# A two-layer decoder on one core: other planned durations and leanings for the list scheduler, and one more wait on GpSimd

**Trace summary.** The page is one execution under the profiler, slowest core; times in us unless marked ns, Lnnn a source line. Parts: engine busy times, 40 slices in busy tenths (PEclk is TensorE's granted clock), DMA queues, the critical chain, the costliest instruction groups (busy, mean ns, idle before and its releaser), DMA issues.

```text
span 943.1 us, 17002 instructions
## 1 busy us (share of the span) xinstructions
PE 825.2 (87%) x6194; PEld 543.0 (58%) x6194; DVE 717.5 (76%) x1704; ACT 575.4 (61%) x1180; POOL 439.3 (47%) x453
## 2 busy tenths in 40 slices
PE   1699997999999978789987999898999998877998
PEld 0445564655877732467863445565677774335776
DVE  3877876987787589787778788678878757979763
ACT  0348866886657553456643879596855756444672
POOL 4346554764553225553333566456655420555420
PEclk9889998999999999899986999998999999999998
DMA  7610000000000000000000000000000000000000
GB/s 102 145 34 1 1 2 1 2 1 2 1 1 1 1 1 0 1 1 1 7 18 0 1 2 1 1 2 1 2 2 1 1 1 1 0 1 1 2 7 17
DMA packets 30733, 8.69 MB, mean 9 GB/s; under 512 B 20451, under 2 KB 30267, under 8 KB 30651
## 3 DMA queue, kind: packets, MB, share of 16 engines
q1 hardware_dynamic: 25904, 7.23, 3.7%
q10 hardware_dynamic: 4747, 0.37, 0.4%
HBM read 6.55 MB, written 1.05 MB: 8 GB/s over the span
## 4 chain that ended last, share of the span: by engine, by line
PE 50%; DVE 29%; ACT 9%; issue 7%; POOL 4%; SPq 1%; DMA 0%; DVEq 0%; POOLq 0%; ACTq 0%
PE psum L800 7%; PE psum L808 6%; PE psum L951 5%; PE psum L970 4%; DVE nmax L1524 4%; PE psum L939 4%; ACT room_p L1270 4%; DVE scratch L1704 3%; DVE sm L1699 3%; PE psum L977 3%; PE psum L821 3%; DVE wide_k L1621 2%; DVE stat L1651 2%; DVE sm L1708 2%; PE psum L785 2%
## 5 line engine op out<-in xcount | busy, mean ns | idle before, releaser
L1920 POOL TENSOR_TENSOR room_p<-room_p,rrec 128x1024 f32<-128x1024 f32 (+3 forms) x128 | 159.4, 1253 | 101.8 <-DVE rrec L1528 101.3
L1270 ACT ACTIVATE room_p<-psum,nmax 128x512 f32<-128x512 f32 x256 | 173.4, 705 | 14.5 <-DVE nmax L1524 14.3
L1524 DVE TENSOR_REDUCE nmax<-psum 128x2 f32<-128x1024 f32 x128 | 153.9, 1209 | 25.5 <-PE psum L800 25.5
L1961 POOL TENSOR_TENSOR rstd<-var_eps,minus_half 128x2 f32<-128x2 f32 x96 | 67.5, 703 | 179.4 <-DVE var_eps L1662 166.5
L1979 POOL TENSOR_TENSOR scratch<-scratch,sm 128x616 f32<-128x616 f32 x64 | 78.1, 1229 | 104.2 <-DVE sm L1710 104.2
L800 PE MATMUL psum<-wide_k,wide_q 32*128 32x512 f32 x512 | 106.8, 644 | 16.2 <-DVE scratch L1540 8.1
L808 PEld LDWEIGHTS psum<-ident,room_p 128*128 128x128 f32 x640 | 70.3, 143 | 47.1 <-issue 30.8
L808 PE MATMUL psum<-ident,room_p 128*128 128x128 f32 x640 | 86.4, 282 | 2.8 <-DVE room_p L1540 2.6
L970 PE MATMUL psum<-wide_k,wide_q 128*128 128x308 f32 x256 | 80.2, 445 | 4.6 <-ACT wide_q L1466 2.2
L1400 ACT ACTIVATE wide_v<-psum 77x1024 f32<-77x1024 f32 x64 | 64.0, 1012 | 28.8 <-PE psum L977 28.6
L977 PE MATMUL psum<-ident,scratch 128*77 128x128 f32 x512 | 68.1, 277 | 8.0 <-POOL scratch L1979 5.0
(11 more groups left out here) (259 smaller groups left out, 1686.9 us busy)
## 6 DMA issues: line engine op xcount, KB each, us to landing
x_in<-in_x_dram SPq DMA_DIRECT2D x8, 128.0 KB, 2.3
li_a<-in_L_xattn_a_li_w_dram SPq DMA_DIRECT2D x4, 256.0 KB, 4.4
out_dram<-x SPq DMA_DIRECT2D x8, 128.0 KB, 1.8
wq_a<-in_L_xattn_a_wq_dram SPq DMA_DIRECT2D x2, 256.0 KB, 3.6
wo_a<-in_L_xattn_a_li_w_dram SPq DMA_DIRECT2D x2, 256.0 KB, 4.0
wide_o<-in_L_ffn_w_dram SPq DMA_DIRECT2D x2, 256.0 KB, 4.1
moe_w<-in_L_ffn_w_dram SPq DMA_DIRECT2D x2, 256.0 KB
wk_a<-in_L_xattn_a_wk_dram SPq DMA_DIRECT2D x1, 256.0 KB, 4.9
```

The source lines that it names most:

```text
L1270: ins = A(p_ring[:, n % P_RING, g, :], ps[:, k, :], ACT.Exp, bias=nmax[b][:, n % 2, g:g + 1], accum_out=rsum[b][:, n % 2, g:g + 1])
L1524: V.tensor_reduce(nmax[b][:, n % 2, 2 * p:2 * p + 2], ps, AX_X, ALU.max, negate=True).then_inc(*by("row_max", n, p))
L1920: G.tensor_tensor(part_p, part_p, last(rrec[b][:, n % 2, 2 * p:2 * p + 2], T - (n % NT) * P), ALU.mult).then_inc(*by("p_scaled", n, p))
L1961: return G.tensor_tensor(dst, src, minus_half[0:src.shape[0], :].to_broadcast([src.shape[0], n]), ALU.pow).then_inc(*by(*tell))
```

**Timings so far.**

| what | before |
|---|---|
| median of three runs | 947.87 us (945.84 to 950.16) |
| profiled execution | 944.86 us, span 943.1 us |
| granted TensorE clock, mean | 0.962 |
| TensorE matmul busy | 825.2 us (87%), 6194 instructions |
| VectorE busy | 717.5 us (76%), 1704 instructions |
| ScalarE busy | 575.4 us (61%), 1180 instructions |
| GpSimd busy | 439.3 us (47%), 453 instructions |
| chain that ended last | TensorE 50%, VectorE 29%, ScalarE 9%, issue 7%, GpSimd 4% |

**Task.**

```python
x = x + _L0_attn_ref(_layernorm(x), ...)            # shift, gate, exp, scan over tokens
x = x + _L0_xattn_ref(_layernorm(x), ctx_512, ...)  # a1: self attention, 16 heads x 32, + MLP 512
                                                    # a2: cross attention on ctx,        + MLP 512
x = x + _L0_ffn_ref(_layernorm(x), ...)             # relu MLP with rounding to small floats
x = x + _L1_attn_ref(_layernorm(x), ...)            # gla: gated linear attention, 16 heads x 8
x = x + _L1_xattn_ref(_layernorm(x), ctx_512, ctx_512, ...)  # xa: cross attention, 16 heads x 8
x = x + _L1_ffn_ref(_layernorm(x), ...)             # 8 experts, the top 2 per token
```

```python
qh = (q @ Wq + bq).reshape(B, LQ, 16, 8).transpose(0, 2, 1, 3)
kh = (k @ Wk + bk).reshape(B, LKV, 16, 8).transpose(0, 2, 1, 3)
vh = (v @ Wv + bv).reshape(B, LKV, 16, 8).transpose(0, 2, 1, 3)
attn = softmax(einsum('bhqd,bhkd->bhqk', qh, kh) / sqrt(8), axis=-1)
out = einsum('bhqk,bhkd->bhqd', attn, vh)
```

**Modification.** The 178 entries of `PLAN` and nearly as many of `LEAN` get other numbers, and one wait is added on GpSimd. The code of the parts, their number, shapes and data types stay. A few of the entries:

```diff
 PLAN = {
...
-    "a1_k.dve": 0.97, "a1_k.pe": 1.26, "a1_mlp.dve": 0.99, "a1_mlp.pe": 1.81, "a1_mlp.pool": 0.54,
...
-    "moe_norm.pe": 0.22, "moe_out.dve": 0.39, "moe_out.pe": 7.16, "moe_rnorm.pool": 0.51,
...
+    "a1_hid.pe": 0.77, "a1_k.dve": 0.76, "a1_k.pe": 2.53, "a1_mlp.dve": 1.91, "a1_mlp.pe": 2.78,
...
+    "gla.c.dve": 1.85, "gla.g.pe": 3.72, "gla.q.pool": 1.73, "gla.s.pe": 1.4, "gla.u.dve": 0.83,
...
+    "moe_norm.act": 0.48, "moe_norm.dve": 0.72, "moe_norm.pe": 0.42, "moe_out.dve": 0.18, "moe_out.pe": 2.91,
...
 }
...
 LEAN = {
...
-    "xa.s.pe": -0.78, "xa.t.pe": -0.84, "xa.v.pe": -0.58, "xa.x.act": -0.18, "xa_norm.act": 0.52,
...
+    "xa.r.dve": -0.47, "xa.s.pe": -0.4, "xa.t.pe": -0.38, "xa.v.pe": -1, "xa.x.act": 0.57,
...
 }
...
                         G.tensor_tensor(qs_ring(b, s)[:, n, :], st_ring(b, s)[:, n, :], q_fm[b], ALU.mult).then_inc(*by("q_applied", s, n))
                         yield "gla", "q", s, n
+                pool.wait_ge(*at("q_applied", G_PAIRS - 1, 1))
                 spread_keys("xa")
                 yield "keys_xa"
```

More of the change, by code:

```diff
@@ L49 @@
 PLAN = {
[13 rows of a table removed]
[L63 to L77, removed]
@@ L83 @@
-    "xa.x.act": 0.88, "xa_norm.act": 0.17, "xa_norm.dve": 0.34, "xa_norm.pe": 0.08, "xa_out.dve": 0.64,
-    "xa_out.pe": 1.08, "xa_out.pool": 0.24, "xa_q.act": 0.48, "xa_q.pe": 0.79, "y_a1.pool": 0.9,
-    "y_a2.pool": 0.24, "y_b1.pool": 0.69, "y_b2.pool": 2.67, "y_xa.pool": 1.26,
[13 rows of a table added]
+    "ck_xa.pe": 0.67, "ck_xa.pool": 0.66, "ctx_norm.act": 0.19, "ctx_norm.dve": 0.07, "ctx_norm.pe": 0.09,
+    "ctx_stats.dve": 0.56, "ctx_stats.pool": 0.77, "ffn.dve": 2.82, "ffn.pe": 0.4, "ffn.pool": 0.73,
+    "ffn_hid.act": 0.48, "ffn_hid.pe": 0.69, "ffn_norm.act": 0.11, "ffn_norm.dve": 0.32, "ffn_norm.pe": 0.2,
@@ new lines @@
+    "gla.c.dve": 1.85, "gla.g.pe": 3.72, "gla.q.pool": 1.73, "gla.s.pe": 1.4, "gla.u.dve": 0.83,
+    "gla_exp.act": 2.29, "gla_in.act": 0.37, "gla_in.dve": 1.55, "gla_in.pe": 2.41, "gla_log.act": 1.78,
+    "gla_log.dve": 1.39, "gla_norm.act": 0.39, "gla_norm.dve": 0.45, "gla_norm.pe": 0.4, "gla_out.dve": 2.4,
+    "gla_out.pe": 0.29, "gla_out.pool": 0.46, "gla_ready.dve": 0.79, "gla_rms.act": 1.2, "gla_rms.dve": 1.41,
+    "gla_rms.pe": 1.09, "gla_soft.act": 1.88, "gla_sq.act": 1.39, "gla_sq.dve": 1.36, "gla_sq.pe": 3.17,
@@ new lines @@
+    "gla_sum.act": 0.35, "in_norm.act": 0.33, "in_norm.dve": 0.56, "in_norm.pe": 0.71, "in_stats.dve": 1.03,
+    "in_stats.pool": 1, "keys_a2.pool": 1.2, "keys_xa.pool": 4.54, "ln1_norm.dve": 2.61, "ln1_norm.pool": 0.3,
+    "ln1_pre.dve": 0.89, "ln2_norm.dve": 1.57, "ln2_norm.pool": 0.98, "ln2_pre.dve": 0.57, "mix_kv.act": 1.76,
+    "mix_kv.pe": 1.18, "mix_norm.act": 0.73, "mix_norm.dve": 0.51, "mix_norm.pe": 0.25, "mix_scan.dve": 1.94,
+    "mixed.dve": 1.42, "mixed.pe": 0.55, "mixed.pool": 0.57, "moe_gates.dve": 0.49, "moe_gates_fm.act": 0.39,
@@ new lines @@
+    "moe_gates_fm.pe": 0.46, "moe_hid.act": 0.82, "moe_hid.pe": 0.56, "moe_mix.dve": 0.46, "moe_mix.pe": 1.2,
+    "moe_norm.act": 0.48, "moe_norm.dve": 0.72, "moe_norm.pe": 0.42, "moe_out.dve": 0.18, "moe_out.pe": 2.91,
+    "moe_rnorm.pool": 1.04, "moe_route.pe": 0.34, "moe_top.act": 0.23, "moe_top.dve": 0.62, "prep.act": 0.14,
+    "prep.dve": 0.86, "prep.pool": 3.24, "prep_c.dve": 0.1, "prep_w.act": 0.99, "prep_w.pe": 1.65,
+    "shift.dve": 1.77, "shift.pe": 1.54, "shift.pool": 0.66, "ungated.pool": 0.53, "xa.e.act": 1.09,
@@ L86 @@
+    "xa.m.dve": 1.33, "xa.o.act": 0.68, "xa.p.pool": 1.09, "xa.r.dve": 1.52, "xa.s.pe": 1.83, "xa.t.pe": 0.61,
+    "xa.v.pe": 0.45, "xa.x.act": 1.02, "xa_norm.act": 0.45, "xa_norm.dve": 0.4, "xa_norm.pe": 0.08,
+    "xa_out.dve": 1.9, "xa_out.pe": 3.17, "xa_out.pool": 0.55, "xa_q.act": 0.63, "xa_q.pe": 0.43,
+    "y_a1.pool": 1.23, "y_a2.pool": 0.68, "y_b1.pool": 0.77, "y_b2.pool": 2.69, "y_xa.pool": 0.24,
 }
 LEAN = {
[13 rows of a table removed]
-    "ck_xa.pe": -0.11, "ck_xa.pool": -0.93, "ctx_norm.act": 0.99, "ctx_norm.dve": -0.92, "ctx_norm.pe": -0.7,
@@ L103 @@
[L103 to L117, removed]
@@ L118 @@
-    "moe_rnorm.pool": 0.34, "moe_route.pe": -0.38, "moe_top.act": -0.33, "moe_top.dve": -0.63,
-    "prep.act": 0.34, "prep.dve": 0.43, "prep.pool": -0.19, "prep_c.dve": 0.94, "prep_w.act": 0.49,
-    "prep_w.pe": -0.75, "shift.dve": -0.2, "shift.pe": -0.48, "shift.pool": 0.02, "ungated.pool": 0.27,
-    "xa.e.act": 0.36, "xa.m.dve": 0.15, "xa.o.act": 0.15, "xa.p.pool": -0.66, "xa.r.dve": -0.64,
-    "xa.s.pe": -0.78, "xa.t.pe": -0.84, "xa.v.pe": -0.58, "xa.x.act": -0.18, "xa_norm.act": 0.52,
-    "xa_norm.dve": -1, "xa_norm.pe": 0.38, "xa_out.dve": 0.6, "xa_out.pe": 0.52, "xa_out.pool": -1,
@@ L124 @@
-    "xa_q.act": -0.63, "xa_q.pe": -0.57, "y_a1.pool": 0.83, "y_a2.pool": -0.61, "y_b1.pool": 0.4,
-    "y_b2.pool": -0.23, "y_xa.pool": 0.8,
[13 rows of a table added]
+    "ck_a2.act": 0.33, "ck_a2.pe": -0.29, "ck_xa.act": -0.02, "ck_xa.pe": -0.02, "ck_xa.pool": -0.23,
+    "ctx_norm.act": -0.21, "ctx_norm.dve": 0.25, "ctx_norm.pe": -0.21, "ctx_stats.dve": -0.23,
+    "ctx_stats.pool": 0.28, "ffn.dve": 0.08, "ffn.pe": -0.5, "ffn.pool": 0.14, "ffn_hid.act": 0.15,
+    "ffn_hid.pe": 0.28, "ffn_norm.act": -0.98, "ffn_norm.dve": -0.85, "ffn_norm.pe": 0.31, "gla.c.dve": 0.12,
@@ new lines @@
+    "gla.g.pe": 0.73, "gla.q.pool": 0.69, "gla.s.pe": 0.53, "gla.u.dve": 0.95, "gla_exp.act": -0.57,
+    "gla_in.act": 0.28, "gla_in.dve": 0.05, "gla_in.pe": -0.73, "gla_log.act": -0.03, "gla_log.dve": 0.62,
+    "gla_norm.act": -0.45, "gla_norm.dve": -0.15, "gla_norm.pe": 0.46, "gla_out.dve": 0.05,
+    "gla_out.pe": -0.24, "gla_out.pool": -0.4, "gla_rms.act": 1, "gla_rms.dve": 1, "gla_rms.pe": 0.56,
+    "gla_sq.act": 0.13, "gla_sq.dve": 0.34, "gla_sq.pe": -0.13, "gla_sum.act": 0.81, "in_norm.act": 0.44,
@@ new lines @@
+    "in_norm.dve": 0.42, "in_norm.pe": 0.84, "in_stats.dve": 0.76, "in_stats.pool": -0.34,
+    "keys_a2.pool": 0.08, "keys_xa.pool": 0.14, "ln1_norm.dve": -1, "ln1_norm.pool": -0.42,
+    "ln1_pre.dve": -0.24, "ln2_norm.dve": -0.86, "ln2_norm.pool": 0.46, "ln2_pre.dve": -0.1, "mix_kv.act": -1,
+    "mix_kv.pe": 0.66, "mix_norm.act": 0.36, "mix_norm.dve": 0.28, "mix_norm.pe": 0.36, "mix_scan.dve": 1,
+    "mixed.dve": 0.48, "mixed.pe": -1, "mixed.pool": -1, "moe_gates.dve": 0.48, "moe_gates_fm.act": -0.32,
@@ new lines @@
+    "moe_gates_fm.pe": -0.58, "moe_hid.act": 0.08, "moe_hid.pe": -0.17, "moe_mix.dve": 0.91,
+    "moe_mix.pe": 0.08, "moe_norm.act": 0.55, "moe_norm.dve": 0.9, "moe_norm.pe": -0.25, "moe_out.dve": 0.74,
+    "moe_out.pe": -0.52, "moe_rnorm.pool": 0.69, "moe_route.pe": -0.4, "moe_top.act": -0.39,
+    "moe_top.dve": 0.56, "prep.act": 0.6, "prep.dve": -0.8, "prep.pool": -0.25, "prep_c.dve": -1,
+    "prep_w.act": -0.76, "prep_w.pe": -0.42, "shift.dve": 0.67, "shift.pe": -0.47, "shift.pool": 0.81,
@@ L126 @@
+    "ungated.pool": 0.83, "xa.e.act": -0.17, "xa.m.dve": 0.07, "xa.o.act": -0.37, "xa.p.pool": -0.37,
+    "xa.r.dve": -0.47, "xa.s.pe": -0.4, "xa.t.pe": -0.38, "xa.v.pe": -1, "xa.x.act": 0.57,
+    "xa_norm.act": 0.07, "xa_norm.dve": -0.17, "xa_norm.pe": -0.64, "xa_out.dve": 0.61, "xa_out.pe": -0.06,
+    "xa_out.pool": -0.52, "xa_q.act": -1, "xa_q.pe": 0.05, "y_a1.pool": 0.09, "y_a2.pool": 0.8,
+    "y_b1.pool": -0.31, "y_b2.pool": -0.65, "y_xa.pool": 0.75,
 }
```

**Outcome.** Slower: a run takes 1.8% more time than it did.

The changed kernel takes 966.6 us (961.58 to 967.2, four runs) against 948.68 us (945.84 to 950.16, four runs): a ratio of 1.0181, 95% interval 1.0139 to 1.0223. It is slower by about 18 us, outside the predicted range.

A forecast was written before the change was run, and what follows sets the result against it. The prediction took TensorE to bound the kernel, with only its idle time movable. From 947.9 us it took 9.2 us for the poor stretches and added 0.3 us for the GpSimd wait: 939.0 us, range 921 to 957.5 us.

The forecast's parts named there:

- TensorE bounds the kernel: Whole kernel: TensorE's instructions fill 825.2 us of a span of 943.1 us, leaving 117.9 us to an order.
- the sum: Whole kernel: 947.9 - 9.2 + 0.3 = 939.0 us, from TensorE's idle time and the added wait.
- the two stretches in which TensorE idles most: 300 to 400 and 800 to 900 us: idle 16.7 and 16.8 us; half of 18.3 us counted as gain, -9.2 us.
- shorter waits of TensorE for VectorE's normalisations: Ahead of the transposes of normalised tokens: 26.3 us of waits; moving VectorE's normalisations or reductions earlier would pay.
- the added wait on GpSimd: Ahead of a 2.7 us spreading that occurs four times: at most 4 x 1.3 = 5.3 us of GpSimd's time, +0.3 us counted.
- the strongest way to a slower kernel: Fair 650 us: new lane collisions cost 1.4 us per 100, poor stretches gain nothing, 957.0 us; slower by over 0.5%: 0.26.

**Why the prediction was wrong.**

The prediction said 939.0 us (921 to 957.5) with 0.55 for faster; the changed kernel took 966.6 us, 1.8% slower. The main cause is TensorE's granted clock, not waits. The new order puts the products that spread the experts' gates, which read only 8 of the 128 rows, closer together at the end of each of the two passes, up to eight back to back, behind the last full-row products of the expert layer's hidden part. There the clock fell from 2.4 to 1.2 GHz and stayed low for 27 us the first time and for the last 25 us the second time, with TensorE busy almost throughout the first and for most of the second. In the kernel before it was low for 3.4 and 7 us at these places (10 us at the first in another execution of its order), and once more for 10 us from 492 us on, behind a wait of 2 us. The products of the expert layer's end took 62.3 us in place of 45.6. With the order untouched and the spreading products given 128 rows (rows of ones against rows of zeros) the kernel took 942.8 us, and with the expert layer's bias products widened as well 938.6 us; the kernel before with both widened took 936.4 us. So with the narrow products out of the way the two orders lie 2.2 us apart, not 18.

Point by point:

- That TensorE bounds the kernel, and that its instructions fill 825.2 us and leave 117.9 us of idle time as all that an order can move. The first half held, the second is the step that failed: the clock was a term that the sum put at nothing. It took the busy time of a fixed list of instructions as fixed. The same 6194 instructions filled 853.0 us in the new order, since busy time is counted at whatever clock is granted (a group of eight spreading products: 1.99 us at the full clock, 3.78 us at half). An order can lose here without one added wait.
- That the two stretches in which TensorE idles most (300 to 400 us and 800 to 900 us) come halfway to the others, -9.2 us. Idle time did fall, by 6.0 us in all, but not there: 16.7 and 16.8 us became 15.1 and 17.4. And the 6.0 us were no gain of the order: with the clock restored the two orders idle for 117.7 and 118.7 us. The likely reason is that the other engines kept their pace while TensorE ran slowly, so it waited for them less.
- That shorter waits of TensorE for VectorE's normalisations would pay. They shrank from 26.3 to 23.2 us, 3.1 us against 27.8 us of added busy time. With both kinds of narrow product widened in the same order they came to 28.9 us, so the new order doesn't shorten them.
- That the added wait on GpSimd costs 0.3 us. It cost nothing that can be measured: alone on the kernel before it gave a ratio of 1.0003 (0.998 to 1.0025).
- That the strongest way to a slower kernel is new collisions between the two lanes, by which TensorE would idle more outside the two poor stretches, 957.0 us. The side was right, the mechanism was not: TensorE idled for 41.1 us there, where it had been 49.7. The clock, whose granted value stood in the rows beside every busy time, was in neither the sum nor the counter-case.

That the order of the tail is enough to bring a long fall about was shown on the kernel before: with only its last 34 TensorE parts put in the changed kernel's order it took 962.6 us against 949.2, and its last 25 us ran at a clock of 0.50. From the start of these parts on it took 14.2 us longer than an execution with the old order, 9.6 us through the slower clock and 4.7 us through added waits. The reverse was not shown: the changed kernel with the old tail took 960.0 us, but in its profile only 1.6 us of the gain lie in the tail, and the clock was still low for the last 15 us.

The remaining 27.8 - 16.7 = 11.1 us of added busy time are spread: the 32-row products of the self attention's scores took 112.4 us in place of 106.8, and still 112.1 us with both kinds of narrow product widened, when the time was back. Other groups pay a few microseconds of low clock at the start of the second pass (0.61 from 500 to 530 us, where 0.84 was). Part of it is scatter: an execution of the old order with the added wait had 832.2 us of busy time, against which the change adds 20.8 us, 14.1 of them in the products of the expert layer's end. How much of the rest is order is open. Whether the gate looks at rows, at the data in them, or at something else that widening changed (the gates also got a buffer of their own) is open as well: the added rows held ones against zeros, and other fillings were not tried. Nor is it shown what spacing keeps the clock up, as groups of four had falls of 3 to 10 us behind them in the old order.

The Trainium skill, "TensorE: Matmul & The Clock Gate", "HAM oscillation — how this bites in real kernels", lays a fall of the clock to gaps in which TensorE waits. The fall of the changed kernel's clock at 472 us had no such gap ahead of it: TensorE was busy for all of the 8 us from 464 to 472 us. Here the measurement decides.

**What to carry to other kernels.**

Before reordering a kernel that is bound by TensorE, read the granted clock beside the busy time, window by window, and note what kind of products stand ahead of each fall; one planned duration per part can't carry this, since the same group took 1.99 us or 3.78 us here by the clock that it met. Products that read few rows can be widened with rows that meet zeros, which cost no time here and gave 12.8 us even in the old order. Keeping them apart is the weaker advice: the old order, which spreads them more, had shorter falls but was not free of them. When two traces differ in busy time with the same instructions, look for the clock first and for waits second.

**What the runs showed of the hardware that was not expected.**

- In the changed kernel the granted clock fell to half at 472 us while TensorE was busy for 100% of the windows before and after, and it stayed there for 27 us of nearly unbroken work, full-row products among it.
- Widening four 8-row products of 256 columns to 128 rows made them no slower but a little faster at full clock: 1.03 us in place of 1.13. The Trainium skill, "TensorE: Matmul & The Clock Gate", "Why this matters for your kernels", has it that a single product of 32 rows takes the time of one of 128; the trace agrees in that fewer rows win nothing, and shows 0.1 us lost on each such group.
- Two executions with the same TensorE instructions in the same order (one with the added wait on GpSimd) differed by 7 us of its busy time (825.2 and 832.2) through the clock, in part at the start of the second pass (0.84 and 0.68 from 500 to 530 us). From the same instruction near the end on they took 42.7 and 42.5 us.
- Three of 16 executions of the kernel before took 957 to 959 us at a mean clock of 0.941 to 0.945, where most took about 950 us at 0.954: the old order meets the low clock too, only less of it and less often.
